# The first batch of a fused tokenizer, attention and expert kernel: loads, banks and orders written anew

## The chip, the cores and the metric

One core of a Trainium2 chip runs the whole kernel. The metric is the device time of one execution in microseconds; a median over runs stands for a kernel.

## The reference

Four images (5 channels, 128 x 128) are cut into 256 patches of 8 x 8 each and projected to 256 features; layer norm and gamma follow. 512 text tokens per image are appended, so a batch has 768 tokens. One gated causal attention block with 16 heads and one top-k expert layer follow:

```python
h = (h - mu) * rsqrt(var + EPS) * gamma            # tokens of the image, from patchify(x) @ W
h = concatenate([h, txt], axis=1)                  # (4, 768, 256)
# attention, on layernorm(h): rmsnorm, q = x @ Wq, k, v = split(x @ Wkv), 16 heads of 64
attn = softmax(where(causal, q @ k.T * SCALE, -max))
h = h + (sigmoid(x @ Wg) * (attn @ v)) @ Wout
# experts, on layernorm(h): probs = softmax(x @ gate_w); each of 8 experts takes its 192 best tokens
y = gelu(xin @ w1) @ w2 * top_p;  h = h + scatter_add(y)
```

## The kernel before, in words

Each engine has its own instruction list, written out by hand; semaphores join them. A batch's 768 tokens are six tiles of 128 (tiles 0 and 1 are the image's, 2 to 5 the text's). Heads are worked in pairs: `project(n, i)` makes piece i of pair n, i = 0, 1 the two halves of the queries, 2, 3 those of the keys (384 tokens each). Numbers are held as a high and a low part, so each product is three matmuls (`three_terms`), a piece is six, and each result goes out of its bank in two steps: ScalarE copies the high part (`project_hi`, `value_hi`, `x_hi`), VectorE writes the difference (`project_lo`, `value_lo`, `x_lo`), which frees the bank. Projections, value pieces, token projections and transposes of x share two banks in turn, `pj_b`; `pj_numbers` counts their order for all engines (`PJ`, `PJ_ACT`), and `pj_full`, `pj_hi` and `pj_free` are the semaphores of the three steps.

A pair's queries and keys are then spread by DMA from the `cut` tiles into `query_both`, `query_max`, `key_both` and `key_max` (`spread`: six transfers for the queries, `which` = 0, and six for the keys, `which` = 1). `max_piece` computes the scores once for their row maxima (TensorE into `mx_b`, VectorE reduces), `turn_maxima` transposes them, ScalarE copies the row, and SyncE's `max_row` writes it as row 64 of `query_max`. `score_piece` computes the scores again, less the maximum, ScalarE takes the exponential, GpSimd the low part, and `weigh_values` multiplies by the values. `first_head(n)` and `second_head(n)` interleave this with the projection of pair n + 2.

Ahead of the first `first_head` stands a start that is written out by hand, and the change is to it alone. Its order on TensorE before the change:

```python
keep_busy(28)                                  # matmuls whose result nobody reads
pe.wait_ge(const_in, CONSTS_IN); pe.wait_ge(img_in_0, 16 * 2 * C_IN)
project_tokens(0, 0), (0, 1); turn_x(0, 1), (0, 3); keep_busy(14)
project(0, 1), (0, 3); keep_busy(6); turn_x(0, 0), (0, 2); keep_busy(7)
project(0, 0), (0, 2); value_piece(0, 3), (0, 4), (0, 5), (0, 0); keep_busy(10)
pe.wait_ge(spread_q, SPREAD); pe.wait_ge(spread_k, SPREAD)
max_piece(0, 0, 0..5); value_piece(0, 1), (0, 2); turn_maxima(0, 0); project(1, 0..3)
```

Around it: SyncE issues ten image loads of 8 partitions each (L451) and the q and k weights of the first two pairs (L532). ScalarE issues the token weights `first_w`, the text, `gamma`, `nw` (the norm weights) and `gw` (the router weights), L1482 to L1489, and waits for all of these constants. VectorE norms the text tiles (2 to 5; the halves i = 1, 3 of x need only text), later the image's tiles: `first_rows((0, 1))` ends with `x_ready`. GpSimd waits for the image, issues the value, gate and remaining q and k weights (L730 to L733), splits the weights of pair 0 into high and low (`split_pair(0)`, L677 and L680), waits for `x_ready`, and computes `wv_lo` (L739). The keys of pair 0 are spread by ScalarE (`spread(act, 1, 0)`), the queries by SyncE.

Of the kernel before, what the change touches and what calls it, by code (L numbers as in the profile page):

```python
# [15 lines left out]
P = 128  # L16
# [46 lines left out]
def fusion_block_kernel(nc, x, txt, tok_W, tok_gamma, norm_w, Wq, Wkv, Wout, Wg, gate_w, w1, w2, out):  # L63
# [21 lines left out]
    FIRST_TAPS = PATCH // 2  # L85
    VCOLS = INNER + HEADS
# [40 lines left out]
    with top:  # L127
# [4 lines left out]
        const_in = sem("const_in")  # L132
        qk_w_in_0 = sem("qk_w_in_0")
# [78 lines left out]
        SPREAD = 6 * 16  # L212
        RING32 = 4
# [7 lines left out]
        CONSTS_IN = 16 * (3 + DC + 1)  # L221
# [141 lines left out]
        def pj_numbers():  # L363
# [18 lines left out]
            for i in (1, 3):  # L382
                fill(("x", 0, i), True)
            for i in (1, 3):
                fill(("proj", 0, i), True)
            for i in (0, 2):
                fill(("x", 0, i), True)
            for i in (0, 2):
                fill(("proj", 0, i), True)
            for i in VALUES_FIRST:  # L390
                fill(("v", 0, i), True)
            proj(1)
            for n in range(NP):
# [42 lines left out]
        PJ, PJ_ACT = pj_numbers()  # L436

# [86 lines left out]
        with nc.Block() as block:  # L524
            @block.sync
            def _(sp):
# [4 lines left out]
                for i, src in enumerate((Wq, Wkv)):  # L531
                    sp.dma_start((wq_raw, wk_raw)[i][:, :, 0:2 * P],  # L532
                                 src.rearrange("(c p) n -> p c n", p=P)[:, :, 0:2 * P]).then_inc(qk_w_in_0, 16)
# [54 lines left out]
                spread(sp, 0, 0)  # L588
# [61 lines left out]
            def _(pool):  # L650

                stage_v = stage[:].rearrange("p (c n) -> p c n", c=DC)
                wq_src = Wq.rearrange("(c p) n -> p c n", p=P)
                wv_src = Wkv.rearrange("(c p) n -> p c n", p=P)
# [73 lines left out]
                pool.wait_ge(img_in_0, 16 * 2 * C_IN)  # L728
                pool.wait_ge(const_in, CONSTS_IN)
                pool.dma_start(stage_v[:, :, HEADS:VCOLS], wv_src[:, :, INNER:2 * INNER]).then_inc(v_w_in, 16)  # L730
                pool.dma_start(stage_v[:, :, 0:HEADS], Wg.rearrange("(c p) n -> p c n", p=P)).then_inc(v_w_in, 16)
                pool.dma_start(wq_raw[:, :, 2 * P:INNER], wq_src[:, :, 2 * P:INNER]).then_inc(qk_w_in, 16)
                pool.dma_start(wk_raw[:, :, 2 * P:INNER], wv_src[:, :, 2 * P:INNER]).then_inc(qk_w_in, 16)  # L733
                pool.wait_ge(qk_w_in_0, 32)
                split_pair(0)

                pool.wait_ge(x_ready, 1)
# [43 lines left out]
            def _(pe):  # L781
# [132 lines left out]
                def turn_x(b, i):  # L914
# [5 lines left out]
                    elif i == 0:  # L920
                        pe.wait_ge(x_ready, b + 1)
# [1381 lines left out]
```

## Time and profile before

| | us |
|---|---|
| Runs before: median of 3 (lowest, highest) | 1147.24 (1146.92, 1151.85) |
| The profiled execution, its own time | 1147.78 |
| Its span, first to last instruction | 1146.0 |
| TensorE busy | 1056.2 (92%) |
| VectorE, ScalarE, GpSimd busy | 816.4, 707.6, 655.4 |
| Mean granted clock of TensorE | 0.971 of 2.4 GHz |

All times are those of one profiled execution, counted from its first instruction. PE is TensorE's matmuls, PEld its weight loads, DVE VectorE, ACT ScalarE, POOL GpSimd, SP SyncE; a name with q (SPq, ACTq) is the issue of a DMA by that engine. L787 is line 787 of the kernel. "PEclk" or "clock" is the granted clock of TensorE as a share of 2.4 GHz: 1.00 is 2.4 GHz, 0.50 is 1.2 GHz. A bracket behind an instruction says how long its engine had been idle and what released it; "issue" there is a wait for which the profile shows no releaser.

### The profile page before, as it was taken

How to read it: one execution, taken by the hardware profiler on the slowest of the kernel's cores; microseconds unless marked ns; L12 is line 12 of the kernel's file. 1: busy time of each engine (PE TensorE's matmuls, PEld its weight loads, DVE VectorE, ACT ScalarE, POOL GpSimd, SP SyncE). 2: the span in 40 equal slices, each digit the busy share in tenths (PEclk: the TensorE clock that was granted, in tenths of full speed). 3: DMA queues.
4: the chain of work that ended last, by engine and by line, in shares of the span. 5: the costliest groups of instructions: out<-in, count | busy, mean ns of one | idle time of the engine just before them, and what ended most of it. 6: DMA issues, size and time to landing. Idle time of an engine off the chain costs nothing.

```text
span 1146.0 us, 27261 instructions
## 1 busy us (share of the span) xinstructions
PE 1056.2 (92%) x10313; PEld 901.9 (79%) x10313; DVE 816.4 (71%) x2351; ACT 707.6 (62%) x1626; POOL 655.4 (57%) x670
## 2 busy tenths in 40 slices
PE   7888998999999999999899998998889999799996
PEld 3556887788787778878678776776789999799996
DVE  4456668767768867776888899888575799366651
ACT  1266665667656567655566765567666767386862
POOL 2357655666655556655555665456916886554433
PEclk7899999999999999999999999999899999899998
DMA  6153211323432122343111132224225755665552
GB/s 168 42 129 74 69 43 43 75 58 62 99 94 56 38 55 54 73 104 90 43 45 43 43 75 76 66 51 119 67 79 167 200 152 143 168 166 150 154 139 28
DMA packets 85565, 103.08 MB, mean 90 GB/s; under 512 B 19674, under 2 KB 78954, under 8 KB 85434
## 3 DMA queue, kind: packets, MB, share of 16 engines
q1 hardware_dynamic: 66846, 78.45, 25.5%
q0 software_dynamic: 10080, 16.28, 7.1%
q10 hardware_dynamic: 8508, 6.61, 2.7%
q8 instruction: 82, 1.34, 0.5%
q14 instruction: 49, 0.40, 0.1%
HBM read 50.67 MB, written 12.73 MB: 55 GB/s over the span
## 4 chain that ended last, share of the span: by engine, by line
PE 66%; DVE 18%; ACT 5%; issue 4%; DMA 3%; POOL 2%; SPq 0%; ACTq 0%; DVEq 0%; POOLq 0%
PE pj_b L787 29%; PE mx_b L787 5%; PE st_b L787 5%; PE mx_b L815 4%; DVE mx_b L1594 4%; PE st_b L833 4%; PE st_b L837 4%; PE o_b L858 3%; PE o_b L862 3%; PE o_b L860 3%; DVE mx L1597 2%; PE tr_b L873 1%; PE st_b L836 1%; POOL p_lo L688 1%; DMA img<-in_x 1%
## 5 line engine op out<-in xcount | busy, mean ns | idle before, releaser
L688 POOL TENSOR_TENSOR p_lo<-p,p_hi 128x512 f16<-128x512 f32 (+1 forms) x384 | 396.8, 1046 | 310.2 <-ACT p_hi L1296 307.9
L1295 ACT ACTIVATE p<-st_b 128x512 f32<-128x512 f32 (+1 forms) x384 | 207.7, 541 | 135.7 <-PE o_b L862 69.6
L1296 ACT ACTIVATE p_hi<-st_b 128x512 f16<-128x512 f32 (+1 forms) x384 | 208.5, 543 | 0.0
L1594 DVE CUSTOM_DVE_ANT_0 mx_b<-mx_b,mask_q 128x128 f32<-128x128 f32 (+3 forms) x384 | 164.0, 467 | 17.2 <-PE mx_b L815 17.0
L837 PE MATMUL st_b<-query_max,key_max 65*128 65x512 f16 (+3 forms) x512 | 158.0, 309 | 0.0
L833 PE MATMUL st_b<-query_both,key_both 128*128 128x512 f16 (+3 forms) x512 | 148.9, 310 | 3.5 <-ACT p_hi L1296 2.7
L858 PE MATMUL o_b<-v_hi,p_hi 128*128 128x65 f16 x1344 | 142.5, 196 | 8.3 <-DVE heads_out L1619 4.6
L858 PEld LDWEIGHTS o_b<-v_hi,p_hi 128*128 128x128 f16 x1344 | 124.7, 99 | 23.5 <-DVE heads_out L1619 12.4
L815 PE MATMUL mx_b<-key_both,query_both 128*128 128x512 f16 (+3 forms) x512 | 125.6, 310 | 18.7 <-DVE mx L1594 8.2
L860 PE MATMUL o_b<-v_lo,p_hi 128*128 128x64 f16 x1344 | 141.5, 194 | 0.0
L862 PE MATMUL o_b<-v_hi,p_lo 128*128 128x65 f16 x1344 | 141.4, 195 | 0.0
L860 PEld LDWEIGHTS o_b<-v_lo,p_hi 128*128 128x128 f16 x1344 | 125.1, 100 | 5.1 <-issue 0.3
L862 PEld LDWEIGHTS o_b<-v_hi,p_lo 128*128 128x128 f16 x1344 | 124.9, 98 | 0.0
L719 POOL DMA_INDIRECT out<-ys,ids x48 | 79.6, 1658 | 78.7 <-ACT ys L1406 65.9
L787 PE MATMUL pj_b<-w_hi,hT_hi 128*128 128x256 f32 x384 | 109.3, 285 | 5.0 <-DVE w_lo L516 3.7
L787 PE MATMUL pj_b<-w_lo,hT_hi 128*128 128x256 f32 x384 | 108.0, 281 | 0.0
L787 PE MATMUL pj_b<-w_hi,hT_lo 128*128 128x256 f32 x384 | 108.0, 281 | 0.0
L787 PE MATMUL pj_b<-xT_hi,wp_hi 128*128 128x384 f32 x256 | 100.4, 392 | 0.3 <-DVE cut_q_lo L1580 0.2
L1597 DVE TENSOR_REDUCE mx<-mx_b 128x1 f32<-128x512 f32 x128 | 86.4, 684 | 11.5 <-PE mx_b L815 10.3
L787 PE MATMUL pj_b<-xT_lo,wp_hi 128*128 128x384 f32 x256 | 86.7, 339 | 0.0
L1371 ACT ACTIVATE w_hi<-w_raw 128x512 fp32r<-128x512 f32 x128 | 79.4, 634 | 11.1 <-DMA w_raw<-in_L_ffn_w 11.1
L787 PE MATMUL pj_b<-xT_hi,wp_lo 128*128 128x384 f32 x256 | 86.1, 336 | 0.0
(205 smaller groups left out, 2981.9 us busy)
## 6 DMA issues: line engine op xcount, KB each, us to landing
w_raw<-in_L_ffn_w SPq DMA_DIRECT2D x60, 512.0 KB, 5.2
query_both<-cut_q_hi SPq DMA_DIRECT2D x128, 96.0 KB, 2.2
query_max<-cut_q_lo SPq DMA_DIRECT2D x64, 96.0 KB, 2.2
key_both<-cut_k_hi SPq DMA_DIRECT2D x62, 96.0 KB, 2.2
key_both<-cut_k_lo SPq DMA_DIRECT2D x62, 96.0 KB, 2.2
key_max<-cut_k_hi SPq DMA_DIRECT2D x62, 96.0 KB, 2.2
ffn_rows<-xn SPq DMA_DIRECT2D x4, 768.0 KB, 4.2
w_raw<-in_L_ffn_w ACTq DMA_DIRECT2D x4, 512.0 KB, 4.2
```

Of the source, the lines that this page charges most:

```text
L688: pool.tensor_tensor(p_lo[:, hd, at:at + w], p32[:, e % RING32, 0:w], p_hi[:, hd, at:at + w], ALU.subtract).then_inc(p_lo_done, 1)
L787: mm = pe.matmul(dst, lhs[a], rhs[c], start=first and i == 0, stop=last and i == 2)
L815: mm = pe.matmul(mx_b[:, i % 2, at:at + w], query_both[:, u, hd, q * P:q * P + P], key_both[:, u, hd, k0:k0 + w], start=True, stop=True)
L833: pe.matmul(dst, key_both[:, u, hd, ks], query_both[:, u, hd, q0:q0 + w], start=True, stop=False)
L837: mm = pe.matmul(dst, key_max[0:65, u, hd, ks], query_max[0:65, u, hd, q0:q0 + w], start=False, stop=True)
L858: pe.matmul(o_v[:, q, 0:DH + 1], p_hi[:, hd, ps_], v_hi[:, j, head, :], start=first, stop=False)
L860: pe.matmul(o_v[:, q, 0:DH], p_hi[:, hd, ps_], v_lo[:, j, head, :], start=False, stop=False)
L862: mm = pe.matmul(o_v[:, q, 0:DH + 1], p_lo[:, hd, ps_], v_hi[:, j, head, :], start=False, stop=last)
L1295: act.activation(p32[:, e % RING32, 0:w], st_b[:, i % 2, 0:w], ACT.Exp, scale=SCALE)
L1296: act.activation(p_hi[:, hd, at:at + w], st_b[:, i % 2, 0:w], ACT.Exp, scale=SCALE).then_inc(st_free, 1)
L1594: r = dve.tensor_tensor_reduce(scores, scores, mask_q[:, 512 - w:512], 1.0, MASKED, ALU.add, ALU.max, mx[:, hd, col:col + 1])
L1597: r = dve.tensor_reduce(mx[:, hd, col:col + 1], scores, AX.X, ALU.max)
```

## The change

Nothing but the start of the first batch is rewritten:

- **Loads.** ScalarE issues the text first, then `first_w` (semaphore `first_w_in`), then `nw` (`norm_w_in`). SyncE issues the ten image loads, waits until they have landed, and then issues `gamma`, the q and k weights of the first two pairs, the value weights, the gate weights, `gw`, and the remaining q and k weights. GpSimd issues none. `const_in` now counts `gamma` and `gw`, and only VectorE waits for it.
- **Weights of pair 0.** Split by ScalarE and VectorE; GpSimd starts `wv_lo` behind them.
- **x in banks of its own.** The four transposed pieces go to `tr_b`, `o_b` and the two of `mx_b`, with semaphores of their own, in place of `pj_b`.
- **Order.** The four projections of pair 0 run in one row, behind both transposes, then four value pieces and `project(1, 0)`; the rest of pair 1 and two value pieces follow the maxima.
- **First spread.** SyncE alone issues it, in finer steps: four transfers of head 0, which `spread_0` counts and the first maxima wait for, then the other eight. `spread_count` replaces the old counts everywhere.
- **Dummies.** 30, 34 and 3 in place of 28, 14, 6, 7 and 10.

```diff
             # pj_numbers: the order of the shared banks
-            for i in (1, 3):
-                fill(("x", 0, i), True)
-            for i in (1, 3):
+            for i in (1, 3, 0, 2):
                 fill(("proj", 0, i), True)
...
+            for i in VALUES_FIRST[:4]:
                 fill(("v", 0, i), True)
             proj(1)
+            for i in VALUES_FIRST[4:]:
+                fill(("v", 0, i), True)
...
+        def spread_count(n):
+            return SPREAD * (n + 1) - SPREAD_0 // 2
+        def first_x_bank(i):
+            return mx_b[:, i // 2] if i % 2 == 0 else (tr_b, o_b)[i // 2]
...
             # SyncE
-                for i, src in enumerate((Wq, Wkv)):
-                    sp.dma_start((wq_raw, wk_raw)[i][:, :, 0:2 * P], ...).then_inc(qk_w_in_0, 16)
+                sp.wait_ge(img_in_0, 16 * 2 * C_IN)
+                sp.dma_start(gamma[:], ...).then_inc(const_in, 16)
+                sp.dma_start(wq_raw[:, :, 0:2 * P], ...).then_inc(qk_w_in_0, 16)
+                sp.dma_start(wk_raw[:, :, 0:2 * P], ...).then_inc(qk_w_in_0, 16)
+                sp.dma_start(stage_v[:, :, HEADS:VCOLS], ...).then_inc(v_w_in, 16)
+                sp.dma_start(stage_v[:, :, 0:HEADS], ...).then_inc(v_w_in, 16)
+                sp.dma_start(gw[:], ...).then_inc(const_in, 16)
+                sp.dma_start(wq_raw[:, :, 2 * P:INNER], ...).then_inc(qk_w_in, 16)
+                sp.dma_start(wk_raw[:, :, 2 * P:INNER], ...).then_inc(qk_w_in, 16)
+                def first_spread():
+                    (q_hi, q_lo), (k_hi, k_lo) = cut
+                    sp.wait_ge(pj_hi, max(PJ_ACT["proj", 0, 0], PJ_ACT["proj", 0, 1]) + 1)
+                    sp.dma_start(query_both[0:64, 0, 0], q_hi[0:DH, :]).then_inc(spread_0, 16)
+                    sp.dma_start(query_both[64:128, 0, 0], q_hi[0:DH, :]).then_inc(spread_0, 16)
+                    sp.wait_ge(pj_hi, max(PJ_ACT["proj", 0, 2], PJ_ACT["proj", 0, 3]) + 1)
+                    sp.dma_start(key_both[0:64, 0, 0], k_hi[0:DH, :]).then_inc(spread_0, 16)
+                    sp.wait_ge(pj_free, max(PJ["proj", 0, 2], PJ["proj", 0, 3]) + 1)
+                    sp.dma_start(key_both[64:128, 0, 0], k_lo[0:DH, :]).then_inc(spread_0, 16)
+                    sp.wait_ge(pj_free, max(PJ["proj", 0, 0], PJ["proj", 0, 1]) + 1)
...
-                spread(sp, 0, 0)
+                first_spread()
             # GpSimd
-                pool.wait_ge(img_in_0, 16 * 2 * C_IN)
-                pool.wait_ge(const_in, CONSTS_IN)
...
-                pool.wait_ge(qk_w_in_0, 32)
-                split_pair(0)
-                pool.wait_ge(x_ready, 1)
+                pool.wait_ge(pair_w, 4)
                 pool.wait_ge(v_w_cut, 1)
             # TensorE
-                keep_busy(28)
-                pe.wait_ge(const_in, CONSTS_IN)
+                keep_busy(30)
+                pe.wait_ge(first_w_in, 32)
                 pe.wait_ge(img_in_0, 16 * 2 * C_IN)
...
-                keep_busy(14)
-                pe.wait_ge(pj_free, PJ["x", 0, 3] + 1)
-                for i in (1, 3):
-                    project(0, i)
-                keep_busy(6)
+                keep_busy(34)
                 for i in (0, 2):
                     turn_x(0, i)
-                keep_busy(7)
-                pe.wait_ge(pj_free, PJ["x", 0, 2] + 1)
-                for i in (0, 2):
+                keep_busy(3)
+                for i in (1, 3, 0, 2):
                     project(0, i)
                 for i in VALUES_FIRST[:4]:
                     value_piece(0, i)
-                keep_busy(10)
-                pe.wait_ge(spread_q, SPREAD)
-                pe.wait_ge(spread_k, SPREAD)
+                project(1, 0)
+                pe.wait_ge(spread_0, SPREAD_0)
                 for i in range(NPIECE):
                     max_piece(0, 0, i)
+                project(1, 1)
+                turn_maxima(0, 0)
+                for i in (2, 3):
+                    project(1, i)
                 for i in VALUES_FIRST[4:]:
                     value_piece(0, i)
-                turn_maxima(0, 0)
-                for i in range(4):
-                    project(1, i)
             # first_head, for n == 0 only
+                        pe.wait_ge(spread_q, spread_count(0))
+                        pe.wait_ge(spread_k, spread_count(0))
             # ScalarE
+                load_text(act, 0, txt_in)
...
-                load_text(act, 0, txt_in)
-                act.dma_start(gamma[:], ...).then_inc(const_in, 16)
...
-                act.dma_start(gw[:], ...).then_inc(const_in, 16)
-                act.wait_ge(const_in, CONSTS_IN)
+                act.wait_ge(norm_w_in, 16 * DC)
...
+                act.wait_ge(qk_w_in_0, 32)
+                for i, raw in enumerate((wq_raw, wk_raw)):
+                    act.activation(wp[0][0][:, i], raw[:, :, 0:P], ACT.Copy).then_inc(pair_hi_0, 1)
                 act.wait_ge(v_w_in, 32)
...
-                spread(act, 1, 0)
-                for i in VALUES_FIRST:
+                for i in VALUES_FIRST[:4]:
                     value_hi(0, i)
+                project_hi(1, 0)
+                project_hi(1, 1)
                 max_row(0, 0)
-                for i in range(4):
+                for i in (2, 3):
                     project_hi(1, i)
+                for i in VALUES_FIRST[4:]:
+                    value_hi(0, i)
             # VectorE
-                dve.wait_ge(const_in, CONSTS_IN)
                 for t in range(NTI):
                     token_moments(0, t)
...
+                dve.wait_ge(const_in, CONSTS_IN)
                 for t in range(NTI):
                     s = dve.tensor_tensor(h_of[0][:, t, :], h_of[0][:, t, :], gamma[:], ALU.mult)
...
+                dve.wait_ge(norm_w_in, 16 * DC)
                 for i in (1, 3):
                     x_lo(0, i)
                 first_rows((0, 1), at + 2).then_inc(x_ready, 1)
-                for i in (1, 3):
-                    project_lo(0, i)
+                dve.wait_ge(pair_hi_0, 2)
+                for i, raw in enumerate((wq_raw, wk_raw)):
+                    dve.tensor_tensor(wp[0][1][:, i], raw[:, :, 0:P], wp[0][0][:, i], ALU.subtract).then_inc(pair_w, 2)
                 for i in (0, 2):
                     x_lo(0, i)
-                for i in (0, 2):
+                for i in (1, 3, 0, 2):
                     project_lo(0, i)
                 for i in VALUES_FIRST[:4]:
                     value_lo(0, i)
+                project_lo(1, 0)
                 for i in range(NPIECE):
                     max_piece(0, 0, i)
                 join_maxima(0, 0)
+                for i in (1, 2, 3):
+                    project_lo(1, i)
                 for i in VALUES_FIRST[4:]:
                     value_lo(0, i)
-                for i in range(4):
-                    project_lo(1, i)
```

## Rows read from the trace of the kernel before

**Rows 1.** The page, busy time of TensorE: us, share of span, instructions
```profile
PE 1056.2 (92%) x10313; PEld 901.9 (79%) x10313; DVE 816.4 (71%) x2351; ACT 707.6 (62%) x1626; POOL 655.4 (57%) x670
```

**Rows 2.** The chain of waits in order of time: start, us, what
```profile
35.58 2.30 PE pj_b L787 x12
...
53.91 0.95 PE pj_b L787 x6
...
67.08 2.44 issue
```

**Rows 3.** Stretches: length; PE, PEld, DVE, ACT, POOL busy; PEclk; DMA share; GB/s
```profile
13.50:15.90 2.40, 0.01 (x1) 0.04 (x1) 2.19 (x9) 0.20 (x1) 0.00 (x0) 0.84 0.58 125
...
15.90:23.10 7.20, 7.20 (x18) 5.66 (x19) 0.43 (x1) 0.38 (x1) 5.32 (x8) 0.50 0.73 211
...
28.50:29.00 0.50, 0.50 (x3) 0.25 (x2) 0.50 (x2) 0.00 (x0) 0.00 (x0) 0.72 0.00 0
...
37.90:50.60 12.70, 8.72 (x34) 6.34 (x35) 2.48 (x6) 2.43 (x9) 3.62 (x7) 0.73 0.37 93
...
50.60:60.80 10.20, 8.63 (x47) 6.58 (x46) 6.52 (x21) 2.63 (x8) 0.00 (x0) 1.00 0.01 3
...
70.00:72.00 2.00, 2.00 (x8) 0.83 (x8) 1.25 (x6) 0.74 (x2) 0.64 (x1) 0.50 0.63 153
```

**Rows 4.** TensorE in order of time: start, us, line, operation, idle before
```profile
5.39 7.64 PE L1168 MATMUL st_b<-mask_q,ident_b 128*128 128x512 bf16 x28 [5.39 <-POOL mask_k L667]
...
15.89 7.19 PE L900 MATMUL pj_b<-first_w,img 80*128 80x256 f32 x16 [2.86 <-DMA img<-in_x]
...
24.71 5.20 PE L1168 MATMUL st_b<-mask_q,ident_b 128*128 128x512 bf16 x14
...
33.14 0.93 PE L923 MATMUL pj_b<-ident,xn 128*128 128x128 f32 x6
...
44.11 0.65 PE L787 MATMUL pj_b<-wv_hi,xT_hi 128*128 128x336 f32 x1 [3.88 <-DVE v_lo L1640]
...
69.52 0.62 PE L815 MATMUL mx_b<-key_both,query_both 128*128 128x128 f16 x3 [2.44 <-issue]
```

**Rows 5.** ScalarE and its queue in order of time
```profile
4.00 0.46 ACTq L1489 DMA_DIRECT2D gw<-in_L_ffn_gate_w  x1
...
14.55 0.20 ACT L1491 ACTIVATE rsm<-nw 128x2 f32<-128x2 f32 x1 [8.79 <-DMA gw<-in_L_ffn_gate_w]
...
39.02 0.51 ACTq L471 DMA_DIRECT2D key_both<-cut_k_hi  x1
...
43.02 0.18 ACT L1335 ACTIVATE gate<-pj_b 128x16 f32<-128x16 f32 x1 [4.62 <-issue]
```

**Rows 6.** VectorE in order of time
```profile
27.03 0.76 DVE L2150 TENSOR_TENSOR h_even<-h_even,gamma 128x256 f32<-128x256 f32 x2
...
31.80 0.73 DVE L2124 TENSOR_SCALAR xn<-h_even,mv,rt 128x256 f32<-128x256 f32 x2
```

**Rows 7.** GpSimd in order of time
```profile
32.61 4.71 POOL L739 TENSOR_TENSOR wv_lo<-stage,wv_hi 128x2080 fp32r<-128x2080 f32 x1 [11.15 <-DVE xn L2124]
```

**Rows 8.** SyncE's queue in order of time, issues
```profile
6.92 3.02 SPq L532 DMA_DIRECT2D wk_raw<-in_L_attn_Wkv  x1
...
59.49 1.15 SPq L471 DMA_DIRECT2D query_both<-cut_q_hi  x2
...
66.45 0.60 SPq L471 DMA_DIRECT2D key_max<-cut_k_hi  x1
...
67.24 0.73 SPq L537 DMA_DIRECT2D query_max<-m_row  x1
```

**Rows 9.** DMA queues, 12 to 15 and 17.5 to 26.5 us; issue, landing
```profile
q1 hardware_dynamic: 502, 0.27, 61.5%
...
q0 software_dynamic: 592, 2.64, 88.3%
...
query_both<-cut_q_hi SPq DMA_DIRECT2D x128, 96.0 KB, 2.2
```

More of the change, by code:

```diff
@@ L85, in fusion_block_kernel @@
     FIRST_TAPS = PATCH // 2
+    FIRST_X = (1, 3, 0, 2)
     VCOLS = INNER + HEADS
@@ L132, in fusion_block_kernel @@
         const_in = sem("const_in")
+        first_w_in = sem("first_w_in")
+        norm_w_in = sem("norm_w_in")
+        pair_hi_0 = sem("pair_hi_0")
+        x0_full = sem("x0_full")
+        x0_hi = sem("x0_hi")
+        x0_lo = sem("x0_lo")
+        spread_0 = sem("spread_0")
         qk_w_in_0 = sem("qk_w_in_0")
@@ L212, in fusion_block_kernel @@
         SPREAD = 6 * 16
+        SPREAD_0 = 4 * 16
         RING32 = 4
@@ L800, in project @@
                         pe.wait_ge(pair_w, 4 * n + 4)
+                    if n == 0 and i in (0, 1):
+                        pe.wait_ge(x0_lo, 4 if i == 0 else 2)
                     for c in range(DC):
@@ L916, in turn_x @@
                     c, half = i // 2, i % 2
-                    bank = pj_empty(("x", b, i))
-                    if b == 0 and half == 1:
-                        pe.wait_ge(x_first, 1)
-                    elif i == 0:
-                        pe.wait_ge(x_ready, b + 1)
+                    if b == 0:
+                        bank = first_x_bank(i)
+                        if half:
+                            pe.wait_ge(x_first, 1)
+                        else:
+                            pe.wait_ge(x_ready, 1)
+                    else:
+                        bank = pj_empty(("x", b, i))
+                        if i == 0:
+                            pe.wait_ge(x_ready, b + 1)
                     for t in range(TH):
@@ L1273, in project_hi @@
                     if half == 0 and n > 0:
-                        act.wait_ge(spread_q if which == 0 else spread_k, SPREAD * n)
+                        act.wait_ge(spread_q if which == 0 else spread_k, spread_count(n - 1))
                     key = ("proj", n, i)
@@ L1325, in x_hi @@
                     key = ("x", b, i)
-                    act.wait_ge(pj_full, PJ[key] + 1)
-                    act.activation(xT[0][:, c, HALF * half:HALF * half + HALF], pj_bank(key)[:, 0:HALF], ACT.Copy,
-                                   scale=nw[:, c:c + 1]).then_inc(pj_hi, 1)
+                    if b == 0:
+                        act.wait_ge(x0_full, FIRST_X.index(i) + 1)
+                        bank, done = first_x_bank(i), x0_hi
+                    else:
+                        act.wait_ge(pj_full, PJ[key] + 1)
+                        bank, done = pj_bank(key), pj_hi
+                    act.activation(xT[0][:, c, HALF * half:HALF * half + HALF], bank[:, 0:HALF], ACT.Copy,
+                                   scale=nw[:, c:c + 1]).then_inc(done, 1)
                 def value_hi(b, i):
```

66 lines of the change are left out of this document (37 added, 29 removed).

## The prediction

> **What bounds the kernel now.** I read the busy shares first [rows 1]: TensorE works 92% of the span, so a change can only pay where TensorE stands still or runs at its lower clock. The chain of work that ended last, read in order of time [rows 2], shows where that is at the start: the projections in pairs, and much later 2.44 us of "issue" in which TensorE does nothing. The busy times by stretch [rows 3] give the price of each stage: from 13.5 to 15.9 us TensorE is idle; from 15.9 to 23.1 us it projects the tokens at a granted clock of 0.50 (1.2 GHz); the clock is back at 2.4 GHz only in the slice 28.5 to 29.0 us; from 37.9 to 50.6 us it is busy for 8.72 of 12.7 us at a mean clock of 0.73; from 50.6 to 60.8 us it runs at 1.00. TensorE's own instructions [rows 4] name the waits: the image at 15.89, VectorE's v_lo for 3.88 us at 44.11; ten dummies follow the value pieces, and the first maxima come at 50.6. ScalarE [rows 5] says what lies behind v_lo: from 39.02 it issues the six key transfers by hand, and only at 43.02 does it copy the first value piece, after 4.62 us. So TensorE's two banks stay full, it idles, its clock falls, and the next value pieces and the dummies run at half speed. The place to watch is the stretch up to the first maxima, 50.6 us; behind it everything follows TensorE and SyncE.
>
> **The image (T, now 15.76).** Taken away from what runs ahead of it: gamma (128 KB) and the router weights (8 KB) on ScalarE's queue, and the first q and k weights (512 KB) behind the image on SyncE's. If time went by bytes, 1.47 (image 0.64, text 0.51, token weights 0.32) of 2.1 MB would be left and T would be about 12. But in the three microseconds ahead of its landing SyncE's queue is all that moves, at a share of only 61.5% with 502 packets [rows 9], 59 ns each: some engines are done and the others still have image rows. What is queued behind the image there costs it nothing; what shares its engines from ScalarE's queue does. Spread over 16 engines that is 8 packets of gamma and 16 of router weights on each; at some 60 to 100 ns about 1.6 us. So T is about 14.1; the bounds are 12 and 15.8 (nothing gained).
>
> The Trainium skill ("DMA: Bandwidth & Descriptors", the section on why a DMA increments its semaphore by 16) says that a transfer is split over the largest number of engines up to 16 that divides the slowest dimension of both sides, which for an image load of 8 partitions is 8 engines; the share of 61.5% agrees. By that rule alone T is the bound of those 8 engines, near 14; by bytes it would be 12.
>
> **Tokens and norms.** The dummies go from 28 to 30, and end at about 13.5 [rows 4]; the gap before the image becomes 0.6 us instead of 2.86, so TensorE comes to the tokens at 2.4 GHz. Sixteen matmuls took 7.2 us at 0.50 [rows 3], half of it, 3.6 us, at 1.00. Whether these matmuls keep the clock up no row shows: before, it stayed at 0.50 through all of them and the transposes, and rose after 4 us of dummies. I take a fall on the way: end at 18.6, with bounds 17.7 and 21.3. From the tokens' end (23.1) to the gamma product is 3.95 us and to the end of the last xn 9.45 us [rows 6]; that chain is unchanged but for its wait: VectorE now wants gamma **and** the router weights, and the latter are sixth in SyncE's queue, behind 1.69 MB. GpSimd's queue moved 2.64 MB in the 9 us from 17.5 to 26.5 [rows 9], so 1.69 MB is 5.8 us; with the 2.2 us that a small transfer takes from issue to landing [rows 9], and 1 us for two loads of short rows, an estimate, that is T + 9 = 23.1. Needed: 18.6 + 3.95 = 22.6. The stall is 0.5 us; the upper bound is the 10.5 us that the same load took before (issued at 4.0, landed 14.55 [rows 5]), starting at T + 4.4, so T + 15, a stall of 6.5 us. What waits behind VectorE there is x_lo, the image rows' norm and the new wp_lo. x_ready: 18.6 + 9.45 + 0.5 = 28.6.
>
> **Weights of the first pair.** GpSimd's split goes to ScalarE (two copies of 256 columns, 0.4 us each, between x_hi and the value weights, where it has time) and VectorE (two differences, 0.42 us each as the gamma product [rows 6], right behind xn). They delay x_lo(0) by at most 0.85 us, in which TensorE transposes. wv_lo (4.71 us [rows 7]) now begins at about 29.6 instead of 32.61 and ends at 34.3, before the value pieces; the split of pair 1 at 36.7, before its projection at 41. No cost.
>
> **First projections (end P, now 37.87).** TensorE after the tokens: six transposes (0.9 us [rows 4], up to 1.6 at half clock), then 34 dummies in a row. Fourteen took 5.20 us with the rise on the way [rows 4]: some 12 at 0.43 and 22 at 0.21 give 9.8 us, so it stands at the second transposes at 30.0, a little after x_ready. Then 0.93, three dummies (0.64), and four pieces. Two took 2.30 us [rows 2]; four with the two banks alternating 4.75. P = 30.0 + 0.93 + 0.64 + 4.75 = 36.3. **Gain 1.5 us**; bounds +5 (clock stays up) and -2.5 (below).
>
> **From P to the first maxima (M).** Now 12.75 us. After the change ScalarE issues nothing there; four value pieces at 0.95 us [rows 2] plus the bank's turn (copy 0.5, difference 0.5) 1.14 each, one projection 1.14: 5.7 us. What M waits for is the four transfers of spread_0. SyncE can issue q_hi's two at P - 0.6, k_hi at P + 0.6, k_lo at P + 1.2, 0.6 us each; a spread lands in 2.2 us [rows 9], three when they crowd: P + 4.4. It is hidden by 1.3 us. No gap, hence full clock and no fall at 42.5. **Gain 7.05 us**; bounds 5 (a landing 2 us late) and 7.5.
>
> **From M to the first head.** Now 10.14 us. One projection less; but its cut_lo stands ahead of the maxima on VectorE (0.8 us), and the same work is chained by two banks at 1.1 us. I come to 10.1: gain 0, bounds -1 and +1. The last eight transfers of the first spread are issued by P + 6.8 = M + 1.1 and land by M + 4, hidden; max_row(0,0) lands at M + 8.2, hidden by 1.9 us.
>
> **The "issue" gap at 67.08.** Before the second head SyncE starts pair 1's spread at 59.49, ends its twelfth issue at 67.05 and TensorE goes on at 69.52 [rows 4, 8]: the gap is this landing. It starts at M + 8.9 because projection (1,1) came late; now its difference ends at M + 6.3 and SyncE starts at M + 6.9: 2 us less. But the maximum row of head 1 is issued at 67.24 = M + 16.6 [rows 8], unchanged, and lands at M + 18.8, where the scores now start at M + 19.5. Gain 0.7. Behind the gap the clock is at 0.50 (the slice 70 to 72 [rows 3]), some 3.5 us long, which costs 1.7; with a pause of 2 us it may still fall, and I take 0.7 of it: **1.4 us**, bounds 0 and 3.5.
>
> **Sum.** 1.5 + 7.05 + 0 + 1.4 = 10 us. The profiled execution took 1147.78 us over a span of 1146.0; it stands 0.5 us above the median, 1147.24. So 1137.8 for such an execution and 1137.2 for a median. All of it lies ahead of 75 us; behind that only wait counts are renumbered, and TensorE, at 92% of the span, sets the pace, so I expect it to be kept.
>
> **Rivals.**
> - *The clock holds and the loads land in time.* Tokens end at 17.7, x_ready 27.3, dummies at 26.0, P = 33.6: gain 4.3 there, 12.8 in all, 1134.4 us. For it: the gap ahead of the tokens is gone. Against: the half clock did not lift on these matmuls. 0.15.
> - *The image is no earlier, or the router weights are late.* With T = 15.8 the gap of 2.3 us drops the clock as now; tokens end at 23.1, 34 dummies begin at 24.8, ten of them at half rate, and end at 34.2: P = 40.4, 2.5 us lost, 6 in all, 1141.2 us. A landing at T + 13 gives about the same. 0.16.
> - *The gain is used up behind M:* spread_0 lands 2 us late, the dummies of the chain are gone so the gap halves the clock, and the second head waits as before: 7.05 falls to about 3.5, 1.4 to 0, total 5, 1142.2 us; within 0.5%. 0.06.
> - *Slower: SyncE's queue backs up.* An issue on it took 3.02 us once (the first k weights, rows 8) where 1.05 is usual. If each of the six up to the router weights took 3 us, they land at T + 21 = 35; x_ready is 40.6 and, TensorE having idled ten microseconds, projections at half clock, P = 51: 13 lost against 8.4 won, 1151.8 at worst. It decides when the weights land after about T + 17. Against: the image, which filled that queue, is in. 0.03.
> - *My forecast* 0.60, by itself 1135 to 1140.
>
> **The numbers.** A measurement here tells apart about 0.5%, 5.7 us: faster is below 1141.5. Forecast and first rival are faster, the second with half of its chance: 0.60 + 0.15 + 0.08 = 0.83. Within: the other half and the third, 0.14. Slower 0.03. The range, 1133.8 to 1142, takes in both neighbours and leaves 0.1 or so at each side together with sums that I mis-sized.
>
> **What would show it.** The image landing at about 14 and no gap over 1 us ahead of the tokens; the granted clock of the tokens; VectorE's gamma product waiting under 1 us for the router weights; ScalarE without an issue between 37 and 43; value pieces back to back at 1.00 and maxima 5.7 us behind the last projection, at about 42; the pause before the second head under 2.4 us. I am wrong if VectorE waits several microseconds at gamma, if TensorE stands before the second transposes long enough to lose its clock, or if the maxima wait for spread_0.

## The result and the profile after

| | before | after |
|---|---|---|
| median of the runs on one chip, us | 1151.85 (7 runs, 1146.92 to 1155.57) | 1141.61 (7 runs, 1137.97 to 1145.03) |
| ratio, 95% interval | | 0.9916, 0.989 to 0.9942 |
| profiled execution, its span, us | 1147.78, 1146.0 | 1141.61, 1139.8 |
| mean granted clock | 0.971 | 0.979 |

The change makes the kernel faster by 0.8%, 10.2 us between the medians of one chip. Between the two profiled executions it is 6.2 us, and a second measurement, experiment 9, gives 0.9949 (0.9925 to 0.9974), which is 4.8 us. The two intervals overlap only between 0.9925 and 0.9942, so the size of the gain is known no better than 0.5 to 0.8%. The runs of these two kernels differ by 7 to 12 us, so the ratio says more than any one time. The median lies in the forecast's range, 4.4 us above the number forecast; the kernel before, too, took 4.6 us more on this chip than the 1147.24 from which the sum started.

On TensorE, the dummies now reach the image, the tokens run without a wait, there is a new pause of 2.18 us before the second transposes, and the maxima begin at 40.59 where they began at 50.6 (the profile after, TensorE in order of time; compare [rows 4]):

```profile
5.39 8.75 PE L1209 MATMUL st_b<-mask_q,ident_b 128*128 128x512 bf16 x30 [5.39 <-POOL mask_k L707]
14.21 4.16 PE L933 MATMUL pj_b<-first_w,img 80*128 80x256 f32 x16
...
19.07 7.29 PE L1209 MATMUL st_b<-mask_q,ident_b 128*128 128x512 bf16 x33
28.54 0.87 PE L961 MATMUL mx_b<-ident,xn 128*128 128x128 f32 x6 [2.18 <-DVE xn L2172]
...
34.33 0.34 PE L818 MATMUL pj_b<-xT_lo,wp_hi 128*128 128x384 f32 x1
34.79 0.42 PE L818 MATMUL pj_b<-wv_hi,xT_hi 128*128 128x336 f32 x1
...
40.59 0.50 PE L848 MATMUL mx_b<-key_both,query_both 128*128 128x128 f16 x3
44.51 1.12 PE L848 MATMUL mx_b<-key_both,query_both 128*128 128x512 f16 x2 [3.42 <-DVE mx L1637]
...
54.20 0.50 PE L848 MATMUL mx_b<-key_both,query_both 128*128 128x128 f16 x3
...
62.55 0.39 PE L866 MATMUL st_b<-query_both,key_both 128*128 128x512 f16 x1 [1.21 <-DMA query_max<-m_row]
```

The same kernel by stretches: length; PE, PEld, DVE, ACT, POOL busy; granted clock; DMA share; GB/s. The tokens (14.2 to 18.4) and the value pieces (34.7 to 40.6) run at 1.00, where [rows 3] had 0.50 and 0.73; but behind the first maxima the clock halves:

```profile
14.20:18.40 4.20, 4.19 (x18) 4.12 (x19) 0.43 (x1) 0.38 (x1) 0.00 (x0) 1.00 0.53 162
...
34.70:40.60 5.90, 5.71 (x31) 4.68 (x31) 2.56 (x6) 2.54 (x9) 3.54 (x6) 1.00 0.57 136
40.60:54.20 13.60, 9.67 (x41) 7.26 (x40) 6.45 (x20) 2.62 (x7) 0.00 (x0) 0.75 0.24 57
43.90:50.70 6.80, 5.85 (x18) 4.30 (x19) 4.43 (x16) 0.64 (x2) 0.00 (x0) 0.51 0.00 0
```

What makes TensorE wait at 44.51 is found by going back one engine at a time. VectorE's maximum is late because the difference in front of it is late (VectorE):

```profile
43.25 0.56 DVE L1623 TENSOR_TENSOR cut_q_lo<-pj_b,cut_q_hi 128x384 f16<-128x384 f32 x1 [2.81 <-ACT cut_q_hi L1314]
43.73 0.29 DVE L1637 CUSTOM_DVE_ANT_0 mx_b<-mx_b,mask_q 128x128 f32<-128x128 f32 x1
```

That difference waits for ScalarE, and ScalarE for a transfer (ScalarE, in order of time):

```profile
39.48 0.43 ACT L1377 ACTIVATE v_hi<-pj_b 128x320 f16<-128x320 f32 x1
42.73 0.49 ACT L1314 ACTIVATE cut_q_hi<-pj_b 128x384 f16<-128x384 f32 x1 [2.81 <-DMA query_max<-cut_q_lo]
...
49.36 0.25 ACT L1340 ACTIVATE m_row<-tr_b 6x128 f16<-6x128 f32 x1
```

And the transfer is the last query one, eleventh of twelve in SyncE's queue, which takes one issue each 0.64 us (SyncE's queue; the router weights, too):

```profile
16.51 0.53 SPq L553 DMA_DIRECT2D gw<-in_L_ffn_gate_w  x1
...
34.17 0.57 SPq L561 DMA_DIRECT2D query_both<-cut_q_hi  x1
...
40.54 0.60 SPq L574 DMA_DIRECT2D query_max<-cut_q_lo  x1
```

So the chain is: transfer issued at 40.54, landed at 42.7, copy `cut_q_hi` of pair 1, difference, first maximum, TensorE's next two banks. The copy writes the tile that the first pair's spread still reads; that is why it must wait.

### The profile page after: what moved, and what is told of

It reads as the page before. It is cut to its first block, busy times and chain, and to the rows that moved or that the text cites. A ratio compares the mean times of both kernels' runs of the same rounds, so it can differ in the third digit from the quotient of the medians.

```text
span 1139.8 us, 27262 instructions
## 1 busy us (share of the span) xinstructions
PE 1050.6 (92%) x10314; PEld 897.5 (79%) x10315; DVE 820.1 (72%) x2353; ACT 708.1 (62%) x1628; POOL 651.2 (57%) x662
## 3 DMA queue, kind: packets, MB, share of 16 engines
q1 hardware_dynamic: 68830, 81.82, 26.5%
## 4 chain that ended last, share of the span: by engine, by line
PE 62%; DVE 19%; ACT 6%; DMA 5%; issue 5%; POOL 2%; SPq 1%; ACTq 0%; DVEq 0%; POOLq 0%
PE pj_b L818 28%; PE mx_b L818 5%; PE st_b L818 4%; DVE mx_b L1637 4%; PE mx_b L848 4%; PE st_b L866 4%; PE st_b L870 4%; PE o_b L891 3%; PE o_b L895 3%; PE o_b L893 3%; DVE mx L1640 2%; PE tr_b L906 1%; POOL p_lo L728 1%; DVE mx L1646 1%; PE st_b L869 1%
## 5 line engine op out<-in xcount | busy, mean ns | idle before, releaser
L891 PE MATMUL o_b<-v_hi,p_hi 128*128 128x65 f16 x1344 | 140.2, 195 | 8.2 <-DVE heads_out L1662 4.6
L893 PE MATMUL o_b<-v_lo,p_hi 128*128 128x64 f16 x1344 | 139.2, 193 | 0.0
L895 PE MATMUL o_b<-v_hi,p_lo 128*128 128x65 f16 x1344 | 139.1, 194 | 0.0
L1640 DVE TENSOR_REDUCE mx<-mx_b 128x1 f32<-128x512 f32 x128 | 86.4, 683 | 13.6 <-PE mx_b L848 12.4
```

Of the source, the lines that this page charges most:

```text
L891: pe.matmul(o_v[:, q, 0:DH + 1], p_hi[:, hd, ps_], v_hi[:, j, head, :], start=first, stop=False)
L893: pe.matmul(o_v[:, q, 0:DH], p_hi[:, hd, ps_], v_lo[:, j, head, :], start=False, stop=False)
L895: mm = pe.matmul(o_v[:, q, 0:DH + 1], p_lo[:, hd, ps_], v_hi[:, j, head, :], start=False, stop=last)
L1640: r = dve.tensor_reduce(mx[:, hd, col:col + 1], scores, AX.X, ALU.max)
```

## The experiments

**1. The difference behind the maxima (dve_late).** One line of VectorE's program moves: the difference of projection (1, 0) comes after the maxima of the first head. The copy on ScalarE waits as before, but nobody stands behind it.

```diff
-                project_lo(1, 0)
                 for i in range(NPIECE):
                     max_piece(0, 0, i)
                 join_maxima(0, 0)
-                for i in (1, 2, 3):
+                for i in range(4):
                     project_lo(1, i)
```

> VectorE takes the difference of projection (1,0) behind the first maxima instead of ahead of them. Theory (ScalarE's copy of projection (1,0) waits for the first queries to be spread, and VectorE's maxima stand behind it): the first maximum is reduced about 0.4 us after TensorE made it, at 41 instead of 43.7 us; TensorE's 3.4 us gap is under 1 us, its clock stays at 1.00, the first head starts at 50 to 51 instead of 54.2 us; 3 to 4 us less than the changed kernel in all. Rival (the maxima wait for something else, a landing of spread_0): VectorE still starts at 43 and nothing moves.

Measured in 10 runs: 1140.11 us, before 1148.84, ratio 0.992 (0.9888 to 0.9951). The pause is gone though the copy is as late as it was (TensorE, then ScalarE, of this kernel):

```profile
41.04 0.90 PE L848 MATMUL mx_b<-key_both,query_both 128*128 128x512 f16 x2 [0.67 <-DVE mx L1637]
```

```profile
42.01 0.49 ACT L1314 ACTIVATE cut_q_hi<-pj_b 128x384 f16<-128x384 f32 x1 [2.82 <-DMA query_max<-cut_q_lo]
```

The maxima begin at 39.87 and the first head at 49.32: 9.45 us where the changed kernel takes 13.6, and the clock stays at 1.00 from 38 to 52 us. This settles the cause of the lost stretch: it was the order on VectorE together with the late copy, worth 4.2 us there. The 3 to 4 us less than the changed kernel that I expected do not show in this comparison, where the ratio is that of the change (0.992 and 0.9916); experiment 9 measures the two side by side.

**2. The query transfers first (q_first).** The same wait, attacked at the other end: the remaining query transfers go ahead of the key ones on SyncE, so that the last query transfer is the eighth issue and not the eleventh.

```diff
                     sp.dma_start(query_max[0:64, 0, 0], q_lo[0:DH, :]).then_inc(spread_q, 16)
-                    sp.dma_start(key_max[0:64, 0, 0], k_hi[0:DH, :]).then_inc(spread_k, 16)
                     sp.dma_start(query_both[0:64, 0, 1], q_hi[DH:P, :]).then_inc(spread_q, 16)
                     sp.dma_start(query_both[64:128, 0, 1], q_hi[DH:P, :]).then_inc(spread_q, 16)
+                    sp.dma_start(query_max[0:64, 0, 1], q_lo[DH:P, :]).then_inc(spread_q, 16)
+                    sp.dma_start(key_max[0:64, 0, 0], k_hi[0:DH, :]).then_inc(spread_k, 16)
```

> All query transfers of the first spread are issued ahead of the last four key transfers, so the last query transfer is the eighth issue in place of the eleventh. Theory (ScalarE's copy waits for the landing of the last query transfer): the copy starts 1.9 us earlier, at 40.8 instead of 42.7, and VectorE's first maximum at 41.8 instead of 43.7. Rival (the copy waits for all twelve, or for something else): it stays at 42.7.

One execution, 1140.64 us. ScalarE's copy comes 2.2 us earlier than after the change, and TensorE's pause shrinks by 1.9 (ScalarE, then TensorE, of this kernel):

```profile
40.54 0.49 ACT L1314 ACTIVATE cut_q_hi<-pj_b 128x384 f16<-128x384 f32 x1 [0.96 <-DMA query_max<-cut_q_lo]
```

```profile
42.33 0.90 PE L848 MATMUL mx_b<-key_both,query_both 128*128 128x512 f16 x2 [1.54 <-DVE mx L1637]
```

The pause follows the landing of the last query transfer. That is the second, independent sign of the same chain. From the maxima (40.28) to the first head (50.21) it takes 9.93 us, with no fall of the clock.

**3. Only SyncE's part, in the kernel before (b_sp_both).** The kernel before, with the second half of the first spread on SyncE instead of ScalarE, and nothing else.

```diff
                 spread(sp, 0, 0)
+                spread(sp, 1, 0)
                 max_row(0, 0)
...
-                spread(act, 1, 0)
```

> The kernel before with one part of the change: SyncE issues the first spread of the keys too, ScalarE nothing. Theory (ScalarE's six issues are what stops TensorE from 40.2 to 44.1 and halves its clock): no gap among the value pieces, no fall at 42.5; but twelve issues in a row on SyncE end at 45.6 and land at 48, so the first maxima start at about 48.5 instead of 50.6: 2 us less. Rival (ScalarE's issues cost nothing that the dummies do not hide): the maxima stay at 50.6.

Measured in 10 runs: 1148.87 us, before 1148.84, ratio 0.9994 (0.9961 to 1.0028). In its profile the value pieces run without the wait of 3.88 us of [rows 4], and the maxima come at 43.65 instead of 50.6; they now wait for the last transfer of the whole spread, which the finer steps of the change avoid (TensorE of this kernel). Not all of these 7 us are due to the edit: the tokens ran at full clock in this execution and the last projection ended at 34.2 instead of 37.87. From there to the maxima it took 9.4 us instead of 12.75, and that part, 3.3 us, is SyncE's:

```profile
15.24 4.16 PE L901 MATMUL pj_b<-first_w,img 80*128 80x256 f32 x16 [0.85 <-DMA img<-in_x]
...
43.65 0.49 PE L816 MATMUL mx_b<-key_both,query_both 128*128 128x128 f16 x3 [2.56 <-DMA key_max<-cut_k_hi]
```

Yet nothing of it is left in the time. Its lead over the profile of before, read at ScalarE's copies of the maximum rows, is 6.0 us at the first, 5.2 at the fifth and 0.1 at the 17th (243.49 us against 243.57). Between the fifth and the 17th, TensorE of this kernel has three stretches of 3.4 us at half clock, near 96, 181 and 209 us, and the kernel before has none (this kernel, then the one before, by stretch):

```profile
96.00:244.00 148.00, 140.25 (x1530) 115.20 (x1530) 106.20 (x326) 92.79 (x216) 86.46 (x96) 0.97 0.23 55
```

```profile
101.00:244.00 143.00, 136.11 (x1529) 111.52 (x1530) 105.01 (x327) 92.64 (x216) 86.46 (x96) 1.00 0.24 57
```

Half of 10.2 us is 5.1, the whole of what was lost. So a lead gained at the start need not reach the end, which the prediction took for granted.

**4. ScalarE's issues put back (keys_act).** The changed kernel with the six key transfers of the first spread issued by ScalarE again, ahead of its first value copy.

```diff
-                    sp.dma_start(key_both[0:64, 0, 0], k_hi[0:DH, :]).then_inc(spread_0, 16)
...
+                act.wait_ge(pj_free, max(PJ["proj", 0, 2], PJ["proj", 0, 3]) + 1)
+                act.dma_start(key_both[0:64, 0, 0], k_hi[0:DH, :]).then_inc(spread_0, 16)
...
```

> The changed kernel, but ScalarE issues the six key transfers of the first spread, behind the last difference of the keys and ahead of its copies of the values, as before the change. Theory (taking these issues off ScalarE is the largest part of the gain): ScalarE copies the first value piece 4 us later than in the changed kernel, at 40 instead of 36; TensorE idles about 4 us with both banks full, its clock falls, and the first maxima come at 46 instead of 40.6. On the other hand the wait of ScalarE's copy of projection (1,0) is then over before it is asked for. Net 2 to 5 us slower than the changed kernel. Rival (with the wait at (1,0) gone it comes out even): within 1 us of the changed kernel at the first head, 54.2.

Measured in 10 runs: 1144.77 us, before 1147.86, ratio 0.9967 (0.995 to 0.9984). The old wait is back with its old form (ScalarE, then TensorE, of this kernel; [rows 5] had 4.62 us):

```profile
42.58 0.18 ACT L1368 ACTIVATE gate<-pj_b 128x16 f32<-128x16 f32 x1 [4.42 <-issue]
```

```profile
43.67 0.65 PE L810 MATMUL pj_b<-wv_hi,xT_hi 128*128 128x336 f32 x1 [3.68 <-DVE v_lo L1683]
```

Here the last projection ends at about 37.6 and the maxima begin at 48.16: 10.5 us instead of 5.92. Taking ScalarE's six issues away is therefore worth 4.6 us up to the maxima. But most of it is given back behind them: with the issues on ScalarE the copy of projection (1, 0) has no transfer left to wait for, and the first head comes 9.9 us behind the maxima (48.16 to 58.07) instead of 13.6. From the last projection to the first head it is 20.4 us here and 19.5 in the changed kernel, a difference of 0.9 us, so my rival, "within 1 us at the first head", describes these profiles. The ratio lies above that of the change in its first measurement and overlaps that of its second (0.9925 to 0.9974). Moving the issues pays fully only once the wait of experiments 1 and 2 is gone.

**5. What the token matmuls do to the clock (gap_tokens, b_dummies).** I had forecast that the sixteen f32 matmuls would run half at the lower clock, since before they ran at 0.50 throughout. The profile after has them at 1.00. Either an idle TensorE ahead of them had halved the clock, or something else in the old order. First try: 21 dummies instead of 30 in the changed kernel, to open the gap again.

```diff
-                keep_busy(30)
+                keep_busy(21)
```

> The changed kernel with 21 dummies ahead of the tokens in place of 30, so that TensorE idles about 2.5 us before the image, as before. Theory (the gap, not the token matmuls, halved the clock in the kernel before): the clock falls, the sixteen token matmuls take 6 to 7 us instead of 4.2, x_ready comes 2 to 3 us later. Rival (the earlier image alone matters): they stay at 4.2 us.

One execution, 1137.25 us. The image landed at 11.72 us in this execution, so there was no gap ahead of the tokens at all and the question stayed open: a miss of the experiment. What it showed instead is that the pause before the second transposes can cost the clock (TensorE, then the stretches, of this kernel):

```profile
11.84 4.16 PE L933 MATMUL pj_b<-first_w,img 80*128 80x256 f32 x16
...
26.15 1.53 PE L961 MATMUL mx_b<-ident,xn 128*128 128x128 f32 x6 [2.17 <-DVE xn L2172]
```

```profile
26.00:30.00 4.00, 3.85 (x14) 3.15 (x15) 2.00 (x5) 1.16 (x2) 3.15 (x1) 0.57 0.02 4
```

Second try, from the other side: the kernel before with 34 dummies instead of 28, which closes the gap of 2.86 us.

```diff
-                keep_busy(28)
+                keep_busy(34)
```

> The kernel before with 34 dummies ahead of the image in place of 28, nothing else. Theory (the idle stretch ahead of the image, not the token matmuls, is what halved the clock): tokens in 4.2 instead of 7.2 us and no half clock up to 29 us; 3 to 4 us less than the kernel before if it usually falls into that state, nothing if it seldom does. Rival (the token matmuls let the clock fall by themselves): they take 7 us here too.

Measured in 12 runs: 1148.18 us, before 1150.55, ratio 0.9983 (0.9966 to 1.0). In its profile the tokens take 4.16 us instead of 7.19 [rows 4], and from the tokens on no stretch is at the lower clock until 41 us, where v_lo is waited for:

```profile
5.39 10.21 PE L1168 MATMUL st_b<-mask_q,ident_b 128*128 128x512 bf16 x34 [5.39 <-POOL mask_k L667]
16.36 4.16 PE L900 MATMUL pj_b<-first_w,img 80*128 80x256 f32 x16 [0.77 <-DMA img<-in_x]
...
41.60 0.65 PE L787 MATMUL pj_b<-wv_hi,xT_hi 128*128 128x336 f32 x1 [3.91 <-DVE v_lo L1640]
```

So the matmuls do not lower the clock by themselves. In all twelve profiles of these experiments they took 3.97 to 4.16 us, behind pauses of 0 to 1.56 us; the one profile with 0.50 is that of the kernel before, with 2.86 us. That leaves the idle stretch as the cause, though no run put it back. How often the old order falls into it stays open: the kernel of experiment 3, with the old 28 dummies, had a gap of 0.85 us and the full clock.

**6. The dummies before the second transposes (few_dummies).** 14 instead of 34.

```diff
-                keep_busy(34)
+                keep_busy(14)
```

> The changed kernel with 14 dummies in place of 34 between the transposes. TensorE has done them at 22 and waits for x_ready until 28.4. Theory (the long row of dummies keeps TensorE's clock up for the first projections): an idle stretch of 6.4 us, the clock at 0.50 for the first projections, P at 38 to 40 instead of 34.7. Rival (the dummies only cover time): P stays at 34.7.

One execution, 1144.48 us. The pause is 6.45 us and the clock is at half from 26 to 33 us:

```profile
27.73 1.54 PE L961 MATMUL mx_b<-ident,xn 128*128 128x128 f32 x6 [6.45 <-DVE xn L2172]
```

```profile
26.00:33.00 7.00, 5.27 (x18) 4.57 (x19) 3.40 (x11) 1.65 (x3) 4.57 (x1) 0.51 0.01 2
```

The last projection ends at about 36.0 with an image at 13.32, against 34.67 with one at 14.09: 22.7 us after the image instead of 20.6, and not at the 38 to 40 that I expected. So the twenty added dummies are worth 2.1 us where they keep the clock up. They do not always: in experiment 5's first profile and in the second one of the change (experiment 9) the clock fell behind 34 dummies too, and the last projection ended 22.2 and 22.1 us after the image, where the dummies are worth about 0.5 us.

**7. The weights issued without a wait (w_ahead).** The first q and k weights behind the image on SyncE, but without waiting for it to land, as the kernel before has them.

```diff
+                sp.dma_start(wq_raw[:, :, 0:2 * P], wq_src[:, :, 0:2 * P]).then_inc(qk_w_in_0, 16)
+                sp.dma_start(wk_raw[:, :, 0:2 * P], wk_src[:, :, 0:2 * P]).then_inc(qk_w_in_0, 16)
                 sp.wait_ge(img_in_0, 16 * 2 * C_IN)
-                sp.dma_start(wq_raw[:, :, 0:2 * P], wq_src[:, :, 0:2 * P]).then_inc(qk_w_in_0, 16)
-                sp.dma_start(wk_raw[:, :, 0:2 * P], wk_src[:, :, 0:2 * P]).then_inc(qk_w_in_0, 16)
```

> The changed kernel with the q and k weights of the first two pairs (512 KB) issued on SyncE's queue right behind the image, without the wait for it, as before the change. Theory (what stands behind the image in its own queue costs it nothing): the image lands between 11.7 and 14.1, as in the four kernels with the new loads. Rival (time goes by bytes): it lands at 15 or later, as in the two with the old loads (15.8 and 15.1).

One execution, 1138.68 us, image at 14.97. That is inside the scatter of the changed kernel's own first loads (11.72 to 15.44 over ten profiles), so it decides nothing: which of the moved loads holds the image back stays open. The issues themselves do cost more while the image is in flight (SyncE's queue of this kernel; 0.43 and 0.46 us behind the landing in the changed kernel):

```profile
6.31 2.25 SPq L547 DMA_DIRECT2D wq_raw<-in_L_attn_Wq  x1
8.61 1.68 SPq L548 DMA_DIRECT2D wk_raw<-in_L_attn_Wkv  x1
```

**8. All of it together (best).** Experiments 1 and 2, the router weights directly behind gamma on SyncE, 24 dummies ahead of the tokens and 38 behind them.

```diff
-                keep_busy(30)
+                keep_busy(24)
...
-                keep_busy(34)
+                keep_busy(38)
```

> The changed kernel with the difference of projection (1,0) behind the first maxima, all query transfers of the first spread early, the router weights right behind gamma, 24 dummies ahead of the tokens in place of 30 and 38 in place of 34 behind them. Theory (the image lands between 11.7 and 14.1 and the 30 dummies end at 14.2 to 14.9, so they are up to 2.5 us too long; VectorE's 0.7 us at gamma goes): tokens start at the landing, 12 to 14, the first head at 48 to 49 against 54.2 in the changed kernel and 49.6 with the maxima alone put first; 4 to 6 us less than the changed kernel. Rival (what is won at the start is given back by clock falls later): no measurable difference from the changed kernel.

Measured in 4 runs: 1134.72 us, before 1147.86, ratio 0.9882 (0.9834 to 0.9929). In its profile the pause before the second transposes is 0.66 us and the first head comes 9.48 us behind the first maxima:

```profile
12.57 4.15 PE L933 MATMUL pj_b<-first_w,img 80*128 80x256 f32 x16
...
26.24 0.87 PE L961 MATMUL mx_b<-ident,xn 128*128 128x128 f32 x6 [0.66 <-DVE xn L2172]
...
38.31 0.50 PE L848 MATMUL mx_b<-key_both,query_both 128*128 128x128 f16 x3
...
47.79 0.50 PE L848 MATMUL mx_b<-key_both,query_both 128*128 128x128 f16 x3
```

**9. The three again on one chip (after_again, dve_late_again, best_again).** The same three kernels, unchanged, measured side by side, since they differ by less than the runs scatter.

> The changed kernel once more, beside the next three, and its start looked at a second time. Theory: 8 to 11 us under the kernel before; tokens at the full clock, ScalarE's copy of projection (1,0) held for 2.8 us by the landing of the first queries, first head 13 to 14 us behind the first maxima. Rival (the first profile was an exception): copy and maxima without that wait.

> The changed kernel with only the difference of projection (1,0) moved behind the first maxima, beside it in the same job. Theory (the wait costs 3.2 us of wall time, as the times of the maximum rows of the two profiles say): 3 us less than the changed kernel, and the intervals of the two ratios just apart. Rival (later falls of the clock give it back): no difference.

> The combined kernel beside the changed one. Theory: 5 to 7 us less than the changed kernel, ratio to the kernel before 0.986 to 0.988. Rival (given back): ratio 0.991.

| kernel | median, us | runs | ratio to before (1150.55, 23 runs) |
|---|---|---|---|
| the change | 1145.79 | 12 | 0.9949 (0.9925 to 0.9974) |
| difference behind the maxima | 1138.97 | 6 | 0.9906 (0.9876 to 0.9935) |
| all together | 1138.08 | 6 | 0.9887 (0.9855 to 0.9919) |

The version with all together is faster than the change; their intervals do not touch. The one moved line is most of that difference, though its own interval overlaps the change's by 0.001. What the rest adds to it is not told apart from nothing. I had expected 8 to 11 us for the change and a ratio of 0.986 to 0.988 for all together; 4.8 us and 0.9887 are less. The second profile of the changed kernel is a poor one, and shows what chance can do to it: image at 15.35, and a pause of 2.04 us that this time does lower the clock, where 2.18 us had not (TensorE, then the stretches, of this execution):

```profile
15.46 4.16 PE L933 MATMUL pj_b<-first_w,img 80*128 80x256 f32 x16 [1.39 <-DMA img<-in_x]
...
29.65 1.24 PE L961 MATMUL mx_b<-ident,xn 128*128 128x128 f32 x6 [2.04 <-DVE xn L2172]
```

```profile
30.00:33.40 3.40, 3.40 (x13) 2.70 (x12) 1.50 (x3) 1.16 (x2) 3.05 (x1) 0.50 0.02 5
```

## Why the prediction was wrong, and what covered it

The forecast gain was 10 us, 0.9%; measured is 0.84% in one comparison and 0.51% in the other. The near match of the first is luck: errors that cancel, and one comparison of two. By its own steps, times from the profile after:

| step | forecast | measured |
|---|---|---|
| image lands | 14.1 | 14.09 |
| tokens end | 18.6, with a fall of the clock | 18.4, at 1.00 throughout |
| VectorE's wait at the gamma product | 0.5 | 0.70 |
| TensorE ready for the second transposes, pause | 30.0, none | 26.36, 2.18 |
| last projection ends (P), gain | 36.3, 1.5 | 34.67, 3.2 |
| P to the first maxima, gain | 5.7, 7.05 | 5.92, 6.8 |
| first maxima to first head, gain | 10.1, 0 | 13.6, -3.5 |
| second head, gain | 1.4 | 2.4 |
| behind it | kept | 9.0 us at 70 us, 6.2 at the end |

**The step that failed is "From M to the first head".** I put it at 10.1 with bounds of one microsecond either way; it took 13.6. I had counted cut_lo(1, 0) ahead of the maxima as 0.8 us of VectorE's work, and the last eight transfers as hidden because the maxima and the scores do not need them before M + 4. Both sums are right and miss the reader that matters: ScalarE's copy of projection (1, 0) writes over the tile that the first pair's query transfers read, so it waits for the landing of the last of them, the eleventh issue, at M + 2.1. The copy's wait became VectorE's, the maxima's and TensorE's, and the idle TensorE then ran at half clock to 50.7. Experiment 2 shortens that wait, experiment 1 takes the maxima out from behind it, and both times the pause shrinks and the fall of the clock goes.

**A wrong assumption with the opposite sign:** the token matmuls. I took the half clock of [rows 3] partly for their own doing; experiment 5 shows that they run at full clock when no long idle stretch stands in front. The tokens' end hardly moved by it, since at full clock they took 4.16 us and not half of 7.2; the effect is on the dummies behind them, of which I had put twelve at half rate. They were done 3.6 us before I had them, and P came 1.6 us earlier. The first rival ("the clock holds and the loads land in time") describes the profile up to P and M better than my forecast: it had P at 33.6. I gave it 0.15.

**Right:** ScalarE's issues as the cause of v_lo's lateness (experiment 4: 4.6 us up to the maxima, of which the failed step took back all but 0.9), spread_0 hidden, x_ready (28.6 forecast, 28.5 measured), no queue backing up on SyncE: its issues behind the image took 0.36 to 0.56 us, which leaves nothing of the slower rival.

**The image** came out at 14.09 against 14.1, but that is one draw. Over ten profiles with the new first loads it landed between 11.72 and 15.44, on the mean 13.6; over three with the old ones the tokens began at 15.24, 15.89 and 16.36. So the gain is about 2 us and the step's direction and size hold, but any single execution can miss it by 2 us. The Trainium skill ("DMA: Bandwidth & Descriptors", the section on why a DMA increments its semaphore by 16) would have such an image load on 8 of the 16 engines, a share of at most one half. The prediction read the 61.5% before as agreeing, but that is more than a half, and after the change, with nothing but the image on SyncE's queue, the share is 60.9% from 9 to 12 us; only in the last three microseconds, 11 to 14, is it 36.2% (packets, MB and share of SyncE's queue up to 14.1 us, then from 9 to 12 and from 11 to 14; 0.65 MB is the image alone):

```profile
q1 hardware_dynamic: 1360, 0.65, 27.3%
```

```profile
q1 hardware_dynamic: 553, 0.26, 60.9%
```

```profile
q1 hardware_dynamic: 342, 0.16, 36.2%
```

So the trace does not bear the rule out for these loads. It does not refute it either, since this share adds up the times of packets and reads 1.05 in one microsecond of the kernel before (42 to 43 us). The bound "near 14" that the prediction took from 8 engines has no row behind it.

**"I expect it to be kept" failed too.** The lead of the changed kernel at ScalarE's copies of the maximum rows is 6.85 us at the first, 8.89 at the fifth, 2.71 at the 25th, 6.00 at the 41st and 6.2 at the end; in its second profile it is 4.1 at the first, -1.7 at the 17th and between -0.7 and -2.5 from there on. Behind 80 us TensorE falls to half clock in seven to eleven further stretches of each profile, most of them 3.4 us long, and such a stretch costs up to half its length. Those near 700, 850 and 985 us stand in all fourteen profiles; others come and go, and the profile of the kernel before is the only one with none between 80 and 370 us. That is where the lead shrinks: from the fifth copy to the 25th the changed kernel has three of them, so up to 5.1 us of the 6.2 lost. Later the kernel before has its own. Added up over slices of one microsecond, from 80 us to TensorE's last matmul, they are 34.2 us before and 34.1 and 41.0 in the two profiles after, 34.1 and 37.5 in the two of the best version. So in the first pair they take nothing on balance, and what lowered the lead from 9.0 to 6.2 us is not shown; in the second profile they take some 3.4 us more than before. Why a fall meets one execution and not the next stays open.

## What to carry to other kernels

Before counting a transfer as hidden, list everyone who waits for it: those who read its target, and also those who want to write over its source. When an instruction is put ahead of another in an engine's order, price it by the time at which its input is ready and not by its own duration. And where an engine's clock depends on its pauses, a gain at the start is worth what several profiles say it is, not what one does.

## What the runs showed of the hardware

- The same loads at the start of the same kernel land up to 3.7 us apart (11.72 to 15.44 us) from one execution to another, with the same other loads in flight.
- Pauses of TensorE of nearly the same length did not act alike on the granted clock: 2.18 us left it at 1.00, and 2.04, 2.15 (experiment 4) and 2.17 us in the same place were followed by 0.50 for about 3.4 us. A pause of 2.56 us ahead of the maxima (experiment 3) was followed by 1.00 up to 45 us and by half clock only from there. Pauses of 3.42, 3.68, 3.91 and 6.45 us were followed by the lower level each time. In experiments 1, 2 and 8 pauses of 0.66, 0.67 and 1.54 us in the same two places were not.
- An issue of the q and k weights on SyncE cost 2.25 and 1.68 us while the image was in flight (experiment 7) and 0.43 and 0.46 us after it had landed (the profile after).
- In all fourteen profiles, TensorE runs stretches of 3.4 us or two to three times that at half clock far behind the start, too: 31 to 41 us in all between 80 us and its last matmul.
